# Transposes of the identity between the first score maxima, and the negated maxima of head 0 turned before three groups of head 1

## The chip, the cores and the metric

The kernel runs on all 8 cores of one Trainium2 chip, one program on every core with other data. The cores do not talk to each other. The metric is the device time in microseconds (us) of the slowest core, so a change helps only if it helps the core that happens to end last.

## What is computed

A transformer block on `x` of shape (2, 1024, 512): normalisation, causal attention with 32 query heads and 8 key/value heads of 16 values each, a projection and a residual, then a second normalisation and a gated feed-forward layer of 1376 inner values, also with a residual.

```python
x = x + attn(layernorm(x))      # q, k rotated; softmax(q k^T / 4, causal) v; then @ Wo.T
x = x + ffn(layernorm(x))       # (silu(x Wg^T) * (x Wu^T)) @ Wd^T
```

## The kernel before, in words

Each core takes one of the two sequences and a quarter of its rows as queries (256 rows), and computes keys and values of all 1024 rows itself. TensorE (PE), VectorE (DVE), ScalarE (ACT), GpSimd (POOL) and the queue that issues transfers (SP) each run their own list of instructions in the order in which the code is written. They meet at semaphores only. No scheduler reorders anything.

The stages of TensorE's list are: transposes of `x` with transposes of the identity between them (`keep_warm`, L1052, whose output nobody reads), the key, query and value projections up to about 41.5 us on core 0, the attention over 8 key/value heads up to about 171 us, the output projection, and the feed-forward layer.

The attention of one key/value head `n` serves its four query heads together. It first needs the maximum of each row of scores, and then computes the scores again, transposed, with the negated maximum added, so that ScalarE can take the exponential straight away. The pieces are:

- `max_scores(n, g)` (L1113): the raw scores of 128 query columns of group `g` (7 down to 0) against 128·(g+1) keys, one or two matmuls with a contraction over 51 rows. They go to PSUM banks 0 to 3: groups 7 to 4 take two banks each, alternating between banks 0, 1 and 2, 3; groups 3 to 0 take one each. Ahead of them TensorE waits on `max_read` until VectorE has read what last lay in those banks.
- `max_unit` on VectorE (L899): adds the mask and takes the row maxima of one group, in the same order, head by head.
- `split_neg_max(n)` on GpSimd (L536 to L544): five small operations that write the negated maxima of a head as three parts in bf16.
- `turn(n, b)` on TensorE (L1131): turns these parts into three rows, for `b` of 0 and 1, four matmuls each, into a ring of three banks (4 to 6). `neg_rows` on ScalarE (L689) copies them into `q_stack`.
- `exp_scores(n, e)` (L1147, with the mask on the diagonal in L1153), for `e` of 0 to 10: the scores for the exponentials, into the same ring; ScalarE takes the exponential (L682) and so frees a ring bank.
- `times_values(n, j)` (L1177, and L1183 for the last head): probabilities times values.

Inside the loop over heads, `MAX_AFTER` sets which maxima stand beside which `exp_scores`: groups 3 to 0 of the next head in steps 0 to 2 and groups 7 to 4 of the head after it in steps 3, 4, 6 and 8. Ahead of the loop, TensorE therefore computes all eight groups of head 0 and groups 7 to 4 of head 1, and then calls `turn(0, b)`, which waits for `split_neg_max(0)`:

```python
            for g in range(ST - 1, -1, -1):
                for _ in max_scores(0, g):
                    pass
            for g in range(ST - 1, ST // 2 - 1, -1):
                for _ in max_scores(1, g):
                    pass
            for b in range(2):
                turn(0, b)
```

Of the kernel before, what the change touches and what calls it, by code (L numbers as in the profile page):

```python
# [26 lines left out]
P = 128  # L27
# [5 lines left out]
ST = SEQ // P  # L33
# [62 lines left out]
def half_of(n):  # L96

    return HALF * ((n // 2) % 2)


def slot_of(n):

    return n // 4 * 2 + n % 2
# [30 lines left out]
def max_at(n, g):  # L134

    return ST * n + ST - 1 - g


def max_banks(g, i):

    return (2 * (i % 2), 2) if g >= ST // 2 else (i % 4, 1)


def max_room(i):

    def banks(j):
        return max_banks(ST - 1 - j % ST, j % ST)
    b0, nb = banks(i)
    for j in range(i - 1, -1, -1):
        c0, nc_ = banks(j)  # L150
        if b0 < c0 + nc_ and c0 < b0 + nb:
            return j + 1
    return 0


def build(nc, x_keys, x_own, wqkv_t, wo_t, wgu_t, wd_t, cos_t, sin_t, masks, v_rows, out):

    with ExitStack() as ctx:
# [3 lines left out]
        def sb(name, shape, dt=F32, scope=ctx):  # L162
            return scope.enter_context(nc.sbuf_tensor(name, shape, dt))

        ps = ctx.enter_context(nc.psum_tensor("banks", [P, 8, CHUNK], F32))
# [9 lines left out]
        y_ps = [ps[:, s, :] for s in (0, 1)]  # L175
        o_last = [ps[:, s, 0:P] for s in (7, 3)]
        xt2_ps = [[ps[:, s, 0:HID // 2] for s in pair] for pair in ((2, 7), (4, 5))]
        still_ps = ps[:, 6, 0:P]
        g_ps = [ps[:, s, 0:OWN] for s in (4, 5)]
        u_ps = [ps[:, s, 0:OWN] for s in (6, 7)]  # L180
# [2 lines left out]
        ident = sb("ident", [P, P])  # L183
# [164 lines left out]
        def wait_stack(engine, n):  # L348

            engine.wait_ge(stack_done[n in DVE_STACKS], stack_count(n))  # L350
# [11 lines left out]
        def k_loads(n):  # L362

            return 16 * TERMS * (HALVES if n < 2 else 1)
# [683 lines left out]
        def _(pe):  # L1048
# [51 lines left out]
            def max_scores(n, g):  # L1100

                i = max_at(n, g)
                half, slot = half_of(n), slot_of(n)
                if g == ST - 1:
                    pe.wait_ge(k_in[n], k_loads(n))
                    wait_stack(pe, n)
                if max_room(i):
                    pe.wait_ge(max_read, max_room(i))
                w = P * (g + 1)
                b0 = CHUNK * max_banks(g, ST - 1 - g)[0]  # L1110
                for k0 in range(0, w, CHUNK):
                    k1 = min(w, k0 + CHUNK)
                    mm = pe.matmul(max_ps[:, b0 + k0:b0 + k1], q_stack[half:half + ROWS, n % 2, g * GCOLS:(g + 1) * GCOLS],  # L1113
                                   k_stack[half:half + ROWS, slot, k0:k1], start=True, stop=True)
                    if k1 == w:
                        mm.then_inc(scores_max, 1)
                    yield

            def ring_room(i):
                if i >= ERING:  # L1120
                    pe.wait_ge(ring_read, i - ERING + 1)
                elif i < HALVES:
                    pe.wait_ge(v_copied, 2 * (i + 1))

            def turn(n, b):

                i = RING_AT["turn", n, b]
                ring_room(i)
                pe.wait_ge(neg_split, 5 * (n + 1))
                for g in range(ST // 2):  # L1130
                    mm = pe.matmul(ring_ps[i % ERING][0:NEG_PARTS, g * P:(g + 1) * P], neg_max[:, :, b * ST // 2 + g], ident16[:, :],  # L1131
                                   start=True, stop=True)
                mm.then_inc(ring_filled, 1)
# [69 lines left out]
            def stay_warm(n):  # L1203

                for _ in range(n):
                    pe.transpose(still_ps, ident[:, :], ident[:, :])

            def turn_x2(a):
                pe.wait_ge(xn2_done[a], 1)
                for half in range(2):  # L1210
                    for kk in range(2):
                        k = 2 * half + kk
                        mm = pe.transpose(xt2_ps[a][half][:, kk * P:(kk + 1) * P], xn2[:, a, k * P:(k + 1) * P], ident[:, :])
                    mm.then_inc(x2_turned, 1)
# [22 lines left out]
            for g in range(ST - 1, -1, -1):  # L1237
                for _ in max_scores(0, g):
                    pass
            for g in range(ST - 1, ST // 2 - 1, -1):  # L1240
                for _ in max_scores(1, g):
                    pass
            for b in range(2):
                turn(0, b)
            for n in range(NKV):
                for e in range(NU):
                    exp_scores(n, e, itertools.chain(*(max_scores(n + ahead, g) for ahead, g in MAX_AFTER.get(e, ())
# [19 lines left out]
            for a in range(OT):  # L1267
                turn_x2(a)
# [91 lines left out]
```

## Time and profile before

| | us |
|---|---|
| median of three runs | 233.07 |
| lowest and highest | 232.71, 233.96 |
| the profiled execution | 232.2 |
| its span on the slowest core (core 0) | 230.4 |
| its span on the fastest core (core 1) | 226.7 |
| TensorE busy in the span | 212.0 (92%) |
| VectorE, ScalarE, GpSimd busy | 117.0, 107.4, 82.0 |

The profile is of one execution. Its time is 0.9 us below the median. A span runs from the first to the last instruction of a core; the 1.8 us beside it lie around the program. The mean granted clock of TensorE is a share of full speed, 1.00 for 2.4 GHz and 0.50 for 1.2 GHz. A busy TensorE is not one that runs at full speed: records of matmuls include their latency, and they overlap.

### The profile page before, as it was taken

The page shows a single profiled execution, that of the slowest core. Times are in us where ns is not written, and L with a number is a line of the kernel's source. Part 1 is how long each engine was busy: PE and PEld are TensorE (multiplying, and loading weights), DVE is VectorE, ACT ScalarE, POOL GpSimd, SP SyncE. Part 2 cuts the span into 40 slices and gives each one's busy share as a digit, 9 for nine tenths or more (in the row PEclk, how much of TensorE's full clock was granted, in tenths as well). Part 3 has the DMA queues.
Part 4 walks back from the last instruction along what each step waited for, and adds up shares of the span by engine and source line. Part 5 has one row for each costly group of instructions (what it writes and reads, how often), then busy time and mean ns, then how long its engine had stood idle before and what let it go on. Part 6 is the DMA issues. An engine that isn't in the chain of part 4 may idle for free.

```text
span 230.4 us, 3867 instructions; the slowest of 8 cores (226.7 to 230.4 us)
## 1 busy us (share of the span) xinstructions
PE 212.0 (92%) x1411; PEld 148.4 (64%) x1411; DVE 117.0 (51%) x272; ACT 107.4 (47%) x216; POOL 82.0 (36%) x115
## 2 busy tenths in 40 slices
PE   4589897778999999999999999999986999999994
PEld 4477686446556565474655645456654999999993
DVE  3496784984527237471473715640067264655312
ACT  3497261405436455474554745544354544335111
POOL 8902863540303005531145121460120045674610
PEclk9999999855555555555555555555799799999998
DMA  6992025787530000815318420174060034100002
GB/s 165 275 329 73 4 74 107 153 143 155 101 93 4 0 0 12 212 53 118 113 24 161 138 91 3 38 162 121 0 182 1 3 91 119 32 0 3 0 0 91
DMA packets 21426, 19.84 MB, mean 86 GB/s; under 512 B 2656, under 2 KB 16736, under 8 KB 21408
## 3 DMA queue, kind: packets, MB, share of 16 engines
q1 hardware_dynamic: 21408, 19.60, 34.0%
q8 instruction: 11, 0.18, 0.3%
q14 instruction: 7, 0.06, 0.1%
HBM read 16.45 MB, written 1.57 MB: 78 GB/s over the span
## 4 chain that ended last, share of the span: by engine, by line
PE 82%; DVE 7%; DMA 3%; issue 3%; ACT 2%; POOL 1%; SPq 1%
PE banks L1147 21%; PE banks L1177 15%; PE banks L1277 14%; PE banks L1289 7%; PE banks L1113 6%; PE banks L1195 4%; PE banks L1131 3%; DMA x_in<-in_x_keys 3%; PE banks L1153 2%; PE banks L1059 2%; DVE x_in L880 1%; PE banks L1087 1%; POOL x_in L500 1%; PE banks L1183 1%; PE banks L1052 1%
## 5 line engine op out<-in xcount | busy, mean ns | idle before, releaser
L899 DVE CUSTOM_DVE_ANT_0 masked<-banks,mask 128x1024 bf16<-128x1024 f32 (+3 forms) x64 | 46.8, 756 | 47.5 <-PE banks L1113 47.4
L682 ACT ACTIVATE probs<-banks 128x512 f32<-128x512 f32 (+3 forms) x88 | 43.8, 518 | 54.8 <-PE banks L1153 49.8
L1147 PE MATMUL banks<-q_stack,k_stack 51*128 51x512 f32 (+1 forms) x96 | 59.1, 653 | 0.7 <-ACT q_stack L689 0.7
L1113 PE MATMUL banks<-k_stack,q_stack 51*128 51x512 f32 (+2 forms) x96 | 43.8, 567 | 2.5 <-DVE maxima L899 2.5
L1147 PEld LDWEIGHTS banks<-q_stack,k_stack 51*128 51x128 f32 x96 | 27.5, 295 | 27.8 <-ACT probs L682 19.5
L1177 PE MATMUL banks<-probs,v_all 128*32 128x256 f32 (+7 forms) x448 | 38.0, 446 | 0.0
L1113 PEld LDWEIGHTS banks<-k_stack,q_stack 51*128 51x128 f32 x96 | 24.3, 302 | 6.4 <-DVE maxima L899 4.5
L1277 PE MATMUL banks<-xn_hi,up_hi 128*128 128x256 f32 (+1 forms) x88 | 25.4, 288 | 0.0
L1277 PE MATMUL banks<-xn_lo,up_hi 128*128 128x256 f32 (+1 forms) x88 | 25.2, 287 | 0.0
L1277 PE MATMUL banks<-xn_hi,up_lo 128*128 128x256 f32 (+1 forms) x88 | 25.1, 286 | 0.0
L577 POOL TENSOR_TENSOR wd_lo<-wd_raw,wd_hi 128x512 fp32r<-128x512 f32 (+1 forms) x11 | 15.0, 1369 | 16.2 <-ACT wd_hi L717 15.5
L1153 PE MATMUL banks<-hidden,mask 64*128 64x128 bf16 x64 | 20.4, 319 | 0.0
L575 POOL CAST wd_hi<-wd_raw 128x512 fp32r<-128x512 f32 (+1 forms) x8 | 9.7, 1208 | 29.8 <-PE banks L1289 29.8
L536 POOL TENSOR_SCALAR neg_max<-maxima 128x8 bf16<-128x8 f32 x8 | 2.2, 279 | 42.6 <-DVE maxima L899 42.5
L1277 PEld LDWEIGHTS banks<-xn_hi,up_hi 128*128 128x128 f32 (+1 forms) x88 | 17.0, 194 | 0.4
L1277 PEld LDWEIGHTS banks<-xn_lo,up_hi 128*128 128x128 f32 (+1 forms) x88 | 17.0, 193 | 0.4
L1277 PEld LDWEIGHTS banks<-xn_hi,up_lo 128*128 128x128 f32 (+1 forms) x88 | 17.0, 193 | 0.0
L1177 PEld LDWEIGHTS banks<-probs,v_all 128*32 128x32 f32 x448 | 11.3, 144 | 8.6 <-issue 2.5
L965 DVE TENSOR_TENSOR up_lo<-up_raw,up_hi 128x1024 fp32r<-128x1024 f32 (+1 forms) x11 | 13.2, 1201 | 5.2 <-ACT up_hi L708 5.1
L1153 PEld LDWEIGHTS banks<-hidden,mask 64*128 64x128 bf16 x64 | 8.9, 139 | 9.3 <-issue 7.1
L1035 DVE TENSOR_TENSOR prod<-banks,gate 128x256 f32<-128x256 f32 (+1 forms) x11 | 4.7, 424 | 18.8 <-PE banks L1277 10.0
L566 POOL TENSOR_TENSOR wo_lo<-wo_raw,wo_hi 128x512 fp32r<-128x512 f32 x4 | 5.1, 1265 | 23.4 <-ACT wo_hi L713 23.4
(137 smaller groups left out, 348.4 us busy)
## 6 DMA issues: line engine op xcount, KB each, us to landing
up_raw<-in_wgu_t SPq DMA_DIRECT2D x10, 512.0 KB, 6.7
wd_raw<-in_wd_t SPq DMA_DIRECT2D x10, 256.0 KB, 3.3
x_in<-in_x_keys SPq DMA_DIRECT2D x8, 256.0 KB, 7.0
q_rows<-q_rows_dram SPq DMA_DIRECT2D x12, 128.0 KB, 3.6
k_stack<-k_parts SPq DMA_DIRECT2D x18, 64.0 KB, 2.4
w_raw<-in_wqkv_t SPq DMA_DIRECT2D x1, 1024.0 KB, 10.7
wo_raw<-in_wo_t SPq DMA_DIRECT2D x4, 256.0 KB, 3.2
w_raw<-in_wqkv_t SPq DMA_DIRECT2D x2, 256.0 KB, 8.2
```

The source lines that it names most:

```text
L575: pool.tensor_copy(wd_hi[0:r, s, :], raw).then_inc(wd_hi_done, 1)
L577: pool.tensor_tensor(wd_lo[0:r, s, :], raw, wd_hi[0:r, s, :].bitcast(F32), ALU.subtract).then_inc(wd_lo_done, 1)
L682: act.activation(probs[:, (NS * n + j) % PRING, at:at + cols], ring_ps[i % ERING][:, 0:cols], ACT.Exp, scale=SCALE).then_inc(ring_read, 1)
L899: dve.tensor_tensor_reduce(masked[:, i % MRING, 0:w], max_ps[:, b0:b0 + w], mask[:, SEQ - w:], 1.0, NEG, ALU.add, ALU.max, maxima[:, n % 2 ...
L965: dve.tensor_tensor(up_lo[:, s, :, :, 0:r].rearrange("p w k c -> p (w k) c"), up_raw[:, i % URAW, :, :, 0:r].rearrange("p w k c -> p (w k) ...
L1113: mm = pe.matmul(max_ps[:, b0 + k0:b0 + k1], q_stack[half:half + ROWS, n % 2, g * GCOLS:(g + 1) * GCOLS], k_stack[half:half + ROWS, slot, ...
L1147: mm = pe.matmul(ring_ps[i % ERING][:, at:at + cols], k_stack[half:half + ROWS, slot, t * P:(t + 1) * P], q_stack[half:half + ROWS, n % 2, ...
L1153: mm = pe.matmul(ring_ps[i % ERING][:, at:at + GCOLS], mask[half:half + HALF, SEQ - P:], hidden[half:half + HALF, :], start=False, stop=True)
L1177: mm = pe.matmul(o_ps[rows, GR * t:].rearrange("p (g r) -> p g r", r=GR), v, head, start=(t == 0), stop=(t == ST - 1), skip_group_check=True)
L1195: mm = pe.matmul(y_ps[a], o[:, pair, a * P:(a + 1) * P], w[:, pair, :], start=(pair == 0 and p == 0), stop=False, skip_group_check=True)
L1277: mm = pe.matmul(bank[0:r, :], b[:, s, w, k, 0:r], x[:, k, :], start=(k == 0 and p == 0), stop=(k == KT - 1 and p == 2))
L1289: mm = pe.matmul(y_ps[a], h[0:r, i % 2, a * P:(a + 1) * P], w[0:r, s, :], start=False, stop=(i == IT - 1 and p == 2), skip_group_check=True)
```

## The change

Nothing is removed, and all other engines keep their instructions and order. TensorE's list gets 60 transposes of the 128x128 identity, written to bank 7, where nobody reads them: five after each of head 0's eight groups (40), twelve after group 7 of head 1, and eight after `turn(0, 1)`. Groups 6, 5 and 4 of head 1 move behind the two `turn` calls and the eight transposes.

```diff
+        first_ps = ps[:, 7, 0:P]
...
+            def fill_rows(n):
+
+                for _ in range(n):
+                    pe.transpose(first_ps, ident[:, :], ident[:, :])
+
...
             for g in range(ST - 1, -1, -1):
                 for _ in max_scores(0, g):
                     pass
-            for g in range(ST - 1, ST // 2 - 1, -1):
+                fill_rows(5)
+            for _ in max_scores(1, ST - 1):
+                pass
+            fill_rows(12)
+            for b in range(2):
+                turn(0, b)
+            fill_rows(8)
+            for g in range(ST - 2, ST // 2 - 1, -1):
                 for _ in max_scores(1, g):
                     pass
-            for b in range(2):
-                turn(0, b)
```

On TensorE, where the value transposes (L1097 before, L1098 now) end and head 0's maxima begin (L1113, now L1114), it stood before:

```order
L1097 MATMUL banks<-ident,x_in 128x128 x8
L1113 MATMUL banks<-k_stack,q_stack 128x512 x3
L1113 MATMUL banks<-k_stack,q_stack 128x384
L1113 MATMUL banks<-k_stack,q_stack 128x512
L1113 MATMUL banks<-k_stack,q_stack 128x256
```

and now:

```order
L1098 MATMUL banks<-ident,x_in 128x128 x8
L1114 MATMUL banks<-k_stack,q_stack 128x512 x2
L1212 MATMUL banks<-ident 128x128 x5
L1114 MATMUL banks<-k_stack,q_stack 128x512
L1114 MATMUL banks<-k_stack,q_stack 128x384
L1212 MATMUL banks<-ident 128x128 x5
```

Five transposes (L1212) now stand behind groups 7 and 6 of head 0, as behind the six groups after them.

On TensorE, from group 7 of head 1 to the first scores for exponentials (L1147, now L1148), with the turns of the negated maxima in L1131 (now L1132), it stood before:

```order
L1113 MATMUL banks<-k_stack,q_stack 128x512 x3
L1113 MATMUL banks<-k_stack,q_stack 128x384
L1113 MATMUL banks<-k_stack,q_stack 128x512
L1113 MATMUL banks<-k_stack,q_stack 128x256
L1113 MATMUL banks<-k_stack,q_stack 128x512
L1113 MATMUL banks<-k_stack,q_stack 128x128
L1131 MATMUL banks<-ident,neg_max 3x128 x8
L1147 MATMUL banks<-q_stack,k_stack 128x512
```

and now:

```order
L1114 MATMUL banks<-k_stack,q_stack 128x512 x2
L1212 MATMUL banks<-ident 128x128 x12
L1132 MATMUL banks<-ident,neg_max 3x128 x8
L1212 MATMUL banks<-ident 128x128 x8
L1114 MATMUL banks<-k_stack,q_stack 128x512
L1114 MATMUL banks<-k_stack,q_stack 128x384
L1114 MATMUL banks<-k_stack,q_stack 128x512
L1114 MATMUL banks<-k_stack,q_stack 128x256
L1114 MATMUL banks<-k_stack,q_stack 128x512
L1114 MATMUL banks<-k_stack,q_stack 128x128
L1148 MATMUL banks<-q_stack,k_stack 128x512
```

The turn stands behind one group of head 1 instead of four, and three groups, with their waits for VectorE, now stand between the turn and the first scores for exponentials.

## Rows read from the trace of the kernel before

**Rows 1.** Cores view: span and mean granted clock of the slowest and fastest core.
```profile
core 0: 230.4 us, clock 0.730
core 1: 226.7 us, clock 0.744
```

**Rows 2.** The page's 40 slices of 5.8 us: TensorE busy and granted clock, in tenths.
```profile
PE   4589897778999999999999999999986999999994
PEclk9999999855555555555555555555799799999998
```

**Rows 3.** TensorE on core 0 by stretch: us, busy (x), granted clock, DMA.
```profile
41.51:44.64 3.13, 1.82 (x8) 1.00 0.52 107
44.64:48.05 3.41, 2.78 (x7) 0.50 1.02 172
```

**Rows 4.** TensorE's timeline, core 0: start, length, what, idle before it.
```profile
41.51 1.10 PE L1113 MATMUL banks<-k_stack,q_stack 51*128 51x512 f32 x4
...
47.57 1.93 PE L1113 MATMUL banks<-k_stack,q_stack 51*128 51x512 f32 x4 [0.59 <-DVE maxima L899]
50.08 1.91 PE L1113 MATMUL banks<-k_stack,q_stack 51*128 51x512 f32 x4 [0.58 <-DVE maxima L899]
51.92 1.02 PE L1131 MATMUL banks<-ident,neg_max 128*3 128x128 bf16 x8
53.67 0.79 PE L1147 MATMUL banks<-q_stack,k_stack 51*128 51x512 f32 x1 [0.73 <-ACT q_stack L689]
54.26 0.62 PE L1113 MATMUL banks<-k_stack,q_stack 51*128 51x512 f32 x1
...
60.44 1.01 PE L1131 MATMUL banks<-ident,neg_max 128*3 128x128 bf16 x8
...
74.17 1.01 PE L1131 MATMUL banks<-ident,neg_max 128*3 128x128 bf16 x8
```

**Rows 5.** VectorE's timeline, core 0: readings of the maxima groups.
```profile
42.24 1.22 DVE L899 CUSTOM_DVE_ANT_0 masked<-banks,mask 128x1024 bf16<-128x1024 f32 x1 [0.28 <-PE banks L1113]
...
47.69 0.28 DVE L899 CUSTOM_DVE_ANT_0 masked<-banks,mask 128x128 bf16<-128x128 f32 x1
...
49.94 1.09 DVE L899 CUSTOM_DVE_ANT_0 masked<-banks,mask 128x896 bf16<-128x896 f32 x1
...
54.92 0.69 DVE L899 CUSTOM_DVE_ANT_0 masked<-banks,mask 128x512 bf16<-128x512 f32 x1 [2.06 <-PE banks L1113]
```

**Rows 6.** GpSimd's timeline, core 0: the last work ahead of the negated maxima, and these.
```profile
48.21 1.03 POOL L358 CAST q_stack<-q_rows 51x1024 fp32r<-51x1024 f32 x1 [1.90 <-DMA q_rows<-q_rows_dram]
49.34 0.24 POOL L536 TENSOR_SCALAR neg_max<-maxima 128x8 bf16<-128x8 f32 x1
...
50.55 0.23 POOL L544 TENSOR_SCALAR neg_max<-max_rest 128x8 bf16<-128x8 f32 x1
```

**Rows 7.** ScalarE's timeline, core 0: the copies of the turned rows.
```profile
52.55 1.06 ACT L689 ACTIVATE q_stack<-banks 3x512 fp32r<-3x512 f32 x2 [7.04 <-PE banks L1131]
```

**Rows 8.** TensorE's timeline at the start, core 0: whole-array transposes.
```profile
1.54 2.82 PE L1052 MATMUL banks<-ident 128*128 128x128 f32 x12 [1.54 <-POOL ident L486]
...
15.78 1.12 PE L1059 MATMUL banks<-ident,xn 128*128 128x128 f32 x4
...
17.33 0.63 PE L1059 MATMUL banks<-ident,xn 128*128 128x128 f32 x4
17.79 0.49 PE L1052 MATMUL banks<-ident 128*128 128x128 f32 x3
```

**Rows 9.** TensorE on core 0, stretch before its second fall.
```profile
174.30:177.76 3.46, 1.40 (x9) 1.00 0.00 0
```

**Rows 10.** TensorE on core 1, about the same work: no fall.
```profile
172.72:176.13 3.41, 1.75 (x14) 1.00 0.00 0
```

**Rows 11.** TensorE's timeline, core 0, last head, just after the clock is back.
```profile
164.25 0.49 PE L1147 MATMUL banks<-q_stack,k_stack 51*128 51x512 f32 x1
164.59 0.23 PE L1153 MATMUL banks<-hidden,mask 64*128 64x128 bf16 x1
```

## The prediction

> **What bounds the kernel now.** I read the cores view first. All eight cores run the same program, yet the slowest spans 230.4 us and the fastest 226.7, and the slower one has the lower mean clock [rows 1]. The slices of the page come next, busy and clock one above the other [rows 2]. TensorE is busy nine tenths or more from slice 16 to slice 31, and in nearly the whole of that the granted clock stands at 0.5. So the attention loop is bound by TensorE at 1.2 GHz, and one head of it takes 13.73 us (the turns of head 1 start at 60.44, those of head 2 at 74.17 [rows 4]). The clock is worth far more here than any single wait.
>
> Where it falls is in the windows of core 0: 1.00 up to 44.64 us, 0.50 from there on [rows 3]. The stretch ahead of the fall starts at 41.51 with the first maxima of head 0. These are matmuls over 51 of the 128 rows, and VectorE sets their pace: TensorE's records fill 1.82 of 3.13 us. At the fall nothing else is new. The page shows the clock back only near slice 28, when the projections over the whole array come in.
>
> The timelines give the wait chain of the stage that the change touches. VectorE starts on the first group at 42.24 and reaches the last one of head 0 at 47.69, done at about 47.98 [rows 5]. GpSimd could not have used it sooner: its cast of `q_rows` waits for a transfer and runs to 49.24, and the five negating steps run from 49.34 to 50.78 [rows 6]. TensorE then is still in group 4 of head 1, so the turn starts at 51.92 [rows 4]. ScalarE copies the turned rows until 53.61 [rows 7], and the scores for the exponentials start at 53.67 [rows 4]. Those 12.2 us from 41.51 to 53.67 are the stage.
>
> **The transposes, their price.** At the high clock four transposes start within 0.46 us (17.33 to 17.79 [rows 8]), 0.115 us each. At the low clock twelve take 2.82 us [rows 8]; less the latency of the last, that is 0.22 us each. The 60 new ones cost TensorE 6.9 us high or 13 us low.
>
> Do such transposes hold the clock up? The granted clock is recorded as 1.00 from the start of the trace, but the durations say otherwise: four transposes take 1.12 us at 15.78 and four take 0.63 us at 17.33 [rows 8], the ratio of the two levels. TensorE had done nothing but transposes before that. So they raised the clock, and I take it that they hold it.
>
> The Trainium skill, page "TensorE: Matmul & The Clock Gate", section "Part 4: PE-mode transpose", says that transposes do not count as work for the clock gate, and so would not bring the full clock. By that rule the clock falls at about 44.6 us as before, and the 60 transposes run at the low level. This is rival three below; the trace does not agree with the rule, by the 1.12 and 0.63 us.
>
> **What they do to head 0's maxima.** High, four 512-column maxima take 1.10 us [rows 4], which makes 0.23 us each after the latency; head 0 has 4608 columns, 9 such units, 2.1 us. Forty transposes add 4.6. Changing between matmuls over 51 rows and whole-array work has a price as well: after projections the first 512-column matmul holds the next one back 0.34 us (164.25 to 164.59 [rows 11]) instead of 0.23, so 0.11 per change, and I take the same for the way back: 16 changes, 1.8 us. That makes 8.5 us of TensorE against the 5.7 us that VectorE takes (42.24 to 47.98). TensorE becomes the pace from group 3 on, and the last reading ends near 49.8 instead of 47.98. If changes cost nothing, it ends near 48.2. Most of this is covered by GpSimd's cast until 49.24: the negated parts are ready between 50.8 and 51.4, against 50.78.
>
> **The turn.** Group 7 of head 1 (0.46 and a change) and twelve transposes (1.4 and a change) follow the last five. In the late case TensorE is through at 52.0 and the turn starts there, 0.1 later than before; in the early case it waits for GpSimd until 50.9 and gains 1.0. The eight small matmuls cost 1.02 us low and about 0.55 high. `q_stack` is ready at 52.4 to 53.5, against 53.61. Reordering gives this step up to 1.1 us, and nothing for certain.
>
> **What stands behind it.** Then come eight transposes (0.9 us and a change), to 52.5 or 53.6, and groups 6, 5 and 4 of head 1. Groups 6 and 4 share banks 2 and 3. Group 6 takes about 0.45 to be computed, 0.3 to reach VectorE, 1.09 to be read [rows 5]; only then may group 4 be written, 0.3 more. The scores for exponentials are queued behind this wait on TensorE. They start near 54.7 in the early case and near 55.8 in the late one, against 53.67: 1.0 to 2.1 us later. Before, these three groups were read while TensorE waited for GpSimd and ScalarE anyway, and VectorE even stood idle for 2.06 us ahead of group 3 [rows 5]. That slack is gone. Now VectorE has 1.09 us and two shorter readings for the moved groups, then groups 3 to 0, and the first steps of head 0 hold back for it.
>
> **What the high clock gives back.** Whatever part of head 0 still runs high is done faster. A scores matmul after a change costs 0.59 low (53.67 to 54.26 [rows 4]) and 0.34 high. But as long as VectorE paces the maxima among those steps, little comes of it. I put it at 0 to 1 us. The step sum is thus 0 to 2.1 us later, and I take 1.4: the changes of shape are measured, so the late case is the nearer one.
>
> **Whether the clock survives head 0.** This decides everything. From the last new transpose on, TensorE's list is maxima and scores over 51 rows with waits for VectorE for some 4 us; the first `times_values`, which fills the array, comes only after step 5. It is the kind of work in which the clock fell at 44.64 [rows 3]. For work on the whole array two stretches bracket the case: 1.40 us of records in 3.46 ahead of a fall on core 0 [rows 9], and 1.75 in 3.41 without one on core 1 [rows 10]. The stretch that fell in rows 3 had 1.82 us in 3.13, more than the one that held, but over 51 rows. So work over 51 rows with gaps does not carry the clock, and the start of head 0 is just that. I expect the fall between 53 and 59 us, at a different point of head 0 on each core, and after it the loop as before: 100 us at full busy did not bring the clock back [rows 2].
>
> **Sum.** Against the profiled execution: 232.2 + 1.4 = 233.6. That execution lies 0.9 below the median, so on the median it is 233.07 + 1.4 = 234.5. Some core meets the worst placing of the late rise and of the second fall in either kernel (3.7 us between slowest and fastest core [rows 1]), which blurs this by about a microsecond.
>
> **Rival one, the clock lasts (faster).** Mechanism: the transposes bridge the waits, and head 0 is dense enough from its first step. At the high clock a step such as scores then mask takes 0.34 instead of 0.59, a factor 0.58, so a head takes 8.0 instead of 13.7 us. If the clock lasts up to head 6 on all cores, seven heads save 40 us: 234.5 - 40 = 195. If it lasts for one head more than I think on the slowest core, 234.5 - 5.7 = 229. The place is the first 4 us after the new transposes. It decides from the point at which all eight cores keep the clock there, since one core that loses it sets the old time. For it: once up in the last head, the clock stayed up [rows 11, 2], though with projections between. Against it: rows 3.
>
> **Rival two, all covered.** The transposes fit TensorE's waits, the turn comes early and the high start of head 0 pays for the three moved groups. Time: 232.5 to 233.6, say 233.1. For it speaks that GpSimd's start at 49.34 hangs on a transfer, not on TensorE. Against it speaks the bank wait of group 4, which no clock shortens.
>
> **Rival three, the clock falls within the stage.** Sixty transposes at 0.22 are 13.2 us, the maxima of the stage at the low clock 6.7 (7936 columns, 15.5 units of 0.43, from 54.26 [rows 4] less its latency), the turn 1.0, some 18 changes 2.7; these 24 us stand for a stage of 12.2, less 1.5 for its high start: 10 us more, 244. It would show as a fall at 44.6 again.
>
> **Chances.** The forecast, clock up through the stage and lost in head 0, 0.62, with a range of its own from 233.6 to 236; all covered 0.17; the clock lasts on all cores 0.13; the fall within the stage or another cost of that size 0.08. The range of 232.0 to 236.5 takes in the forecast and the covered case. About 0.5% (1.2 us) is what a measurement can tell from no change. A third of the forecast's chance and nearly all of rival two lie within it: same 0.35, faster 0.13, slower 0.52.
>
> **What would show it.** The granted clock of core 0 should read 1.00 from 44.6 to about 53 and 0.50 from 59 on. The turn should start between 50.9 and 52.0, and the first scores between 54.7 and 55.8, with TensorE waiting for VectorE's maxima ahead of group 4. The turns of head 1 should start near 61.8 and each later head keep its 13.7 us. I am wrong if a head takes 8 us on every core, if the fall is at 44.6, or if the first scores start before 54.

## The result, and the profile after

The changed kernel takes 236.42 us (median of 4, 235.23 to 238.4), the kernel before takes 233.51 us (median of 4, 232.71 to 234.45) beside it. The ratio is 1.0127, with a 95% interval from 1.0067 to 1.0187. The profiled execution took 236.03 us. The change makes the kernel slower by about 1.3%, on the forecast side, but by twice the forecast amount (2.9 instead of 1.4 us). That is inside the forecast range by less than 0.1 us (its upper end is 236.5), and above the range of 233.6 to 236 that the forecast itself had. Where single cores lose the clock in some executions only, the intervals leave these executions out, and the text gives the spans instead.

The cores view of the changed kernel, slowest and fastest core, answers to [rows 1]:

```profile
core 0: 234.3 us, clock 0.752
core 7: 207.6 us, clock 0.873
```

Seven cores span 228.5 to 234.3 us. Core 7 is 19 us faster than the fastest core in [rows 1]; that one was not foreseen. It is not all the change's doing: of 384 spans of the kernel before that were taken beside the experiments (8 cores, 48 executions) three are 204.5, 206.0 and 206.1 us, while the slowest core of each of these three executions took 230.1 us or more. The slices of the slowest core, 5.9 us each, answer to [rows 2]:

```profile
PE   4589889998999999999999999999996999999994
PEclk9999999999555555555555555555599799999999
```

The clock now stays up two slices longer than before, and comes back one slice later. Between these two points the loop looks the same. TensorE on core 0 by stretch (us, busy, clock, DMA), to be read against [rows 3]:

```profile
41.00:44.60 3.60, 3.60 (x22) 1.00 0.57 119
44.60:50.00 5.40, 5.40 (x33) 1.00 0.78 145
50.00:53.00 3.00, 3.00 (x26) 1.00 0.63 121
53.00:56.00 3.00, 2.16 (x14) 1.00 1.05 207
56.00:58.08 2.08, 2.04 (x11) 1.00 0.68 115
58.08:61.50 3.42, 3.24 (x17) 0.50 0.07 12
```

There is no fall at 44.6 us. TensorE has no gap from the first maxima to 53 us; then 2.16 us of records in 3.00, and the clock is gone at 58.08. On the other cores it falls between 56.0 and 59.9 us.

TensorE's timeline of core 0 through the stage, against [rows 4]:

```profile
40.71 0.70 PE L1114 MATMUL banks<-k_stack,q_stack 51*128 51x512 f32 x2
41.34 0.76 PE L1212 MATMUL banks<-ident 128*128 128x128 f32 x5
42.04 0.67 PE L1114 MATMUL banks<-k_stack,q_stack 51*128 51x512 f32 x2
42.64 0.77 PE L1212 MATMUL banks<-ident 128*128 128x128 f32 x5
...
49.91 0.73 PE L1114 MATMUL banks<-k_stack,q_stack 51*128 51x512 f32 x2
50.57 1.53 PE L1212 MATMUL banks<-ident 128*128 128x128 f32 x12
52.03 0.61 PE L1132 MATMUL banks<-ident,neg_max 128*3 128x128 bf16 x8
52.57 1.09 PE L1212 MATMUL banks<-ident 128*128 128x128 f32 x8
53.59 1.01 PE L1114 MATMUL banks<-k_stack,q_stack 51*128 51x512 f32 x4
55.45 0.56 PE L1114 MATMUL banks<-k_stack,q_stack 51*128 51x512 f32 x2 [0.84 <-DVE maxima L900]
55.85 0.45 PE L1148 MATMUL banks<-q_stack,k_stack 51*128 51x512 f32 x1
...
62.07 1.01 PE L1132 MATMUL banks<-ident,neg_max 128*3 128x128 bf16 x8
```

VectorE's and GpSimd's timelines of core 0 at the same place, against [rows 5, 6]:

```profile
49.32 0.29 DVE L900 CUSTOM_DVE_ANT_0 masked<-banks,mask 128x128 bf16<-128x128 f32 x1 [0.52 <-PE banks L1114]
...
54.30 1.09 DVE L900 CUSTOM_DVE_ANT_0 masked<-banks,mask 128x896 bf16<-128x896 f32 x1 [2.39 <-PE banks L1114]
```

```profile
47.72 1.03 POOL L359 CAST q_stack<-q_rows 51x1024 fp32r<-51x1024 f32 x1 [2.20 <-DMA q_rows<-q_rows_dram]
49.79 0.24 POOL L537 TENSOR_SCALAR neg_max<-maxima 128x8 bf16<-128x8 f32 x1 [1.04 <-DVE maxima L900]
```

The stage began 0.80 us earlier on this core than in the profile before (40.71 against 41.51), so its steps are compared by their distance from the first maximum. The cores of one profile differ as much in that start (40.32 to 41.80 us before, 40.13 to 41.52 after), so it is not counted as an effect. On all eight cores of the changed kernel the first three distances agree within 0.02 us; the fourth hangs on where the clock falls and lies between 20.68 and 21.87. Before, the four lie within 0.3 us.

| from the first maximum, us | before, core 0 | after, core 0 |
|---|---|---|
| last reading of head 0's maxima ends | 6.46 | 8.90 |
| turn starts | 10.41 | 11.32 |
| first scores start | 12.16 | 15.14 |
| turn of head 1 starts | 18.93 | 21.36 |

VectorE now waits for TensorE ahead of the last group of head 0 (0.52 us), and GpSimd waits 1.04 us for VectorE, where before it went from its cast into the negating steps. The turn waits for nothing that the records show: TensorE itself is last. Between turn and first scores there were 1.75 us, now there are 3.82. VectorE stands idle for 2.39 us ahead of group 6, reads it for 1.09 us, and TensorE waits 0.84 us for that before it may write group 4.

From the turn of head 1 on the loop keeps its pace (a head takes 13.74 us, 62.07 to 75.81, and the next 14.69, in turn, as in the kernel before), until the clock returns: at 170.72 us on core 0, at 164.10 before. In the profile before, the last whole set of projections in the loop ran at the high level (0.40 us a matmul); now it runs at the low one (0.63 us). So the 3.9 us between the two spans (234.3 and 230.4) are 1.63 us in place at the turn of head 1 and about 2.2 us at the return of the clock.

### The profile page after: what moved, and what is told of

Its sections match the earlier page's. It is cut to its first block, busy times and chain, and to the rows that moved or that the text cites. A ratio compares the mean times of both kernels' runs of the same rounds, so it can differ in the third digit from the quotient of the medians.

```text
span 234.3 us, 3987 instructions; the slowest of 8 cores (207.6 to 234.3 us)
## 1 busy us (share of the span) xinstructions
PE 217.5 (93%) x1471; PEld 152.5 (65%) x1471; DVE 116.8 (50%) x272; ACT 107.4 (46%) x216; POOL 82.0 (35%) x115
## 4 chain that ended last, share of the span: by engine, by line
PE 82%; DVE 8%; DMA 3%; issue 3%; ACT 2%; POOL 1%; SPq 1%
PE banks L1148 20%; PE banks L1178 15%; PE banks L1288 14%; PE banks L1300 7%; PE banks L1114 6%; PE banks L1196 4%; PE banks L1212 3%; PE banks L1132 3%; DMA x_in<-in_x_keys 3%; PE banks L1154 2%; DVE stats L808 1%; DVE x_in L881 1%; PE banks L1088 1%; PE banks L1184 1%; POOL x_in L501 1%
## 5 line engine op out<-in xcount | busy, mean ns | idle before, releaser
L1148 PE MATMUL banks<-q_stack,k_stack 51*128 51x512 f32 (+1 forms) x96 | 58.7, 648 | 0.0
L1148 PEld LDWEIGHTS banks<-q_stack,k_stack 51*128 51x128 f32 x96 | 27.3, 291 | 27.2 <-ACT probs L683 19.5
L1114 PE MATMUL banks<-k_stack,q_stack 51*128 51x512 f32 (+2 forms) x96 | 41.9, 536 | 1.1 <-DVE maxima L900 1.0
L1114 PEld LDWEIGHTS banks<-k_stack,q_stack 51*128 51x128 f32 x96 | 22.3, 278 | 4.3 <-DVE maxima L900 1.9
L1178 PEld LDWEIGHTS banks<-probs,v_all 128*32 128x32 f32 x448 | 11.3, 144 | 8.6 <-issue 2.5
```

Of the source, the lines that this page charges most:

```text
L1148: mm = pe.matmul(ring_ps[i % ERING][:, at:at + cols], k_stack[half:half + ROWS, slot, t * P:(t + 1) * P], q_stack[half:half + ROWS, n % 2, ...
L1178: mm = pe.matmul(o_ps[rows, GR * t:].rearrange("p (g r) -> p g r", r=GR), v, head, start=(t == 0), stop=(t == ST - 1), skip_group_check=True)
```

## The experiments

All kernels before that were timed beside these lie between 232.55 and 233.56 us in the median. A trace exists of one execution of each kernel; of the others the text has the span and the mean clock of each core.

**Transposes alone.** The order of the kernel before, with the transposes added.

```diff
             for g in range(ST - 1, -1, -1):
                 for _ in max_scores(0, g):
                     pass
+                fill_rows(5)
             for g in range(ST - 1, ST // 2 - 1, -1):
                 for _ in max_scores(1, g):
                     pass
+            fill_rows(12)
             for b in range(2):
                 turn(0, b)
+            fill_rows(8)
```

> The 60 transposes of the changed kernel, with groups 6 to 4 of head 1 back ahead of them and of the turn: 5 after each group of head 0, then all four groups of head 1, 12 transposes, the turn, 8 transposes. Theory A (the loss is made of two terms, the pace of the transposes and the bank wait of the moved groups): the bank wait goes, but the turn now stands behind the four groups and the twelve, so the first scores start 15 to 17 us after the first maximum (15.1 in the changed kernel, 12.2 in the kernel before). Head 1's readings are over by then, so head 0 runs denser, and on some cores the clock stays up into the heads; those cores span 205 to 225 us, while the slowest loses the clock between 48 and 56 us and spans 233 to 236. Theory B (the loop can't hold the high clock, however it is entered): all cores 231 to 237.

Measured: 236.23 us (median of 6, 234.89 to 238.57). The cores view of one execution:

```profile
core 0: 200.4 us, clock 0.949
core 1: 203.9 us, clock 0.933
core 2: 204.2 us, clock 0.904
core 3: 204.6 us, clock 0.917
core 4: 233.1 us, clock 0.756
core 5: 222.5 us, clock 0.813
core 6: 222.0 us, clock 0.813
core 7: 199.6 us, clock 0.949
```

The time is as expected, the cores are faster than expected: in 30 of 48 spans (8 cores, 6 executions) a core took under 210 us. In one execution seven cores took 200.5 to 205.3 us, core 4 took 234.6, and the time was 236.41. In the execution shown, cores 1 and 3 kept the clock from the first maxima to 116 and 117 us. The other six lost it at 52.4 to 54.5 us and had it back at 56.7 to 59.2; core 4 lost it again at 61.3 and stayed low. So the transposes do far more for the clock than the time shows, and one core hides it. In the changed kernel only 1 span of 40 (8 cores, 5 executions) was under 210 us, so the move of the turn undoes most of what the transposes bring. That it does so by putting groups 6 to 4 and their wait for VectorE right ahead of head 0 fits the places of the falls, but is argued and not shown.

With the transposes there, the move costs nothing up to the first scores. TensorE's timeline of core 1, which kept the clock, first maximum at 40.78 us:

```profile
54.99 0.61 PE L1132 MATMUL banks<-ident,neg_max 128*3 128x128 bf16 x8
56.55 0.49 PE L1148 MATMUL banks<-q_stack,k_stack 51*128 51x512 f32 x1
```

The first scores start 15.77 us after the first maximum, where the changed kernel needs 15.14. On the six cores that lost the clock it takes 17.3 to 18.7 us, more than the expected 15 to 17.

**Move alone.** The order of the changed kernel, without any of the 60 transposes.

```diff
-                fill_rows(5)
...
-            fill_rows(12)
...
-            fill_rows(8)
```

> The new order of the maxima and the turn, without any transposes. Theory A: the turn starts when the negated maxima are there (about 9.4 us after the first maximum instead of 10.4), but the three moved groups wait on the bank in low clock, so the first scores start about 13.2 us after the first maximum, 1.0 later than before; the clock falls within 4 us of the first maximum on every core as before. Time 234.0 to 235.0, ratio 1.003 to 1.007. Rival (the order is a gain and only the transposes cost): the first scores start 0.5 to 1 us earlier than before, 232.5, ratio 0.997.

Measured: 234.13 us (median of 7), ratio 1.0068, interval 1.0017 to 1.0118, as expected. TensorE's timeline of core 4, the slowest:

```profile
50.42 1.01 PE L1132 MATMUL banks<-ident,neg_max 128*3 128x128 bf16 x8 [2.21 <-POOL neg_max L545]
51.37 1.75 PE L1114 MATMUL banks<-k_stack,q_stack 51*128 51x512 f32 x4
53.67 0.90 PE L1114 MATMUL banks<-k_stack,q_stack 51*128 51x512 f32 x2 [0.55 <-DVE maxima L900]
54.37 0.73 PE L1148 MATMUL banks<-q_stack,k_stack 51*128 51x512 f32 x1
```

and TensorE by stretch on the same core, up to its fall and behind it:

```profile
40.79:42.84 2.05, 1.12 (x6) 1.00 0.70 146
42.84:46.25 3.41, 3.25 (x8) 0.50 0.98 156
```

The turn now starts 8.7 to 9.6 us after the first maximum, 0.8 to 1.7 earlier than before, and it is GpSimd that it waits for. But turn to first scores takes 3.95 us instead of 1.75, and the first scores come 0.5 to 1.4 us later than before. By itself this part costs 0.7%. The clock falls at 42.8 to 45.3 us on all cores. The only difference from the changed kernel is the transposes, and there it lasts to 56.0 us or longer on all eight: they do hold the clock.

**Head 0 bridged.** The changed kernel, and whole-array work in the waits of head 0's steps too: transposes of the identity into bank 7 while nothing is accumulated there, and behind step 4 matmuls of the identity that write to columns of that bank which nobody reads.

```diff
+            LOOP_FILL = [(4, 5, 3, 2, 3, 2, 1, 1, 0, 0, 0), (0,) * NU]
+            def fill_loop(n, e):
+                for _ in range(LOOP_FILL[min(n, 1)][e]):
+                    if n == 0 and e < 5:
+                        pe.transpose(loop_ps, ident[:, :], ident[:, :])
+                    else:
+                        pe.matmul(loop_ps, ident[:, :], ident[:, :], start=False, stop=False, skip_group_check=True)
...
                     exp_scores(n, e, ...)
+                    if e < 2 or n == 0:
+                        fill_loop(n, e)
```

> The changed kernel, and whole-array work also inside head 0's steps: 4, 5, 3, 2 and 3 transposes after steps 0 to 4 and 2, 1 and 1 fp32 matmuls of the identity after steps 5 to 7. Theory A (the clock is lost in head 0 only because its first steps are work over 51 rows with waits, and the loop holds the clock once it is dense): the clock stays up past head 0 on all or nearly all cores, a head takes 9.1 to 9.4 us instead of 13.7 or 14.7 there, and the median span falls by 10 to 25 us; cores lose it later at different heads, the slowest still spans 215 to 235. Theory B (head 0 is not special, the loop can't hold the clock): it falls by 60 us on every core, the added work costs 1 to 3 us, 237 to 240.

Measured: 243.6 us (median of 6). Three cores of the profiled execution kept the clock to 118 or 120 us and took 202.7 to 205.0 us. Five lost it at 55.7 to 57.9 us and took 239 to 242. The time is 7 us above that of the changed kernel, and the extra work that now ran at the low level accounts for it: on these five cores the turn of head 1 starts 28.6 to 29.8 us after the first maximum instead of 20.7 to 21.9. Both theories missed: the median span did not fall, and not every core lost the clock. The falls come at the end of groups 6 to 4 or up to 2 us behind it, with little or none of the added work ahead of them, so these groups are the likely weak stretch.

**The whole loop bridged.** The order of the kernel before, 1 to 4 transposes after each group, and work in all heads.

```diff
-                fill_rows(5)
+                fill_rows((2, 2, 2, 2, 2, 4, 3, 3)[g])
...
+            for g in range(ST - 1, ST // 2 - 1, -1):
+                for _ in max_scores(1, g):
+                    pass
+                fill_rows((1, 4, 4, 4)[g - 4])
+            fill_rows(2)
...
+            LOOP_FILL = [(4, 5, 3, 2, 3, 2, 1, 1, 0, 0, 0), (1, 2, 0, 0, 0, 1, 0, 1, 0, 0, 0), (1, 3, 0, 0, 0, 2, 1, 0, 0, 0, 0)]
```

> The order of the kernel before; 2 to 4 transposes after each group of head 0 and 1 to 4 after each of head 1's, 2 ahead of the turn and 8 after it, the work of e3 in head 0, and in the later heads one or two fp32 matmuls of the identity after steps 0, 1, 5 and 7, more in the last two heads, where the maxima run out. Theory A: the clock stays up on all cores through most of the attention, heads take 9 to 9.6 us, and the time is 203 to 215. Theory B: 236 to 242.

Measured: 268.94 us (median of 4, 246.71 to 269.74), a clear miss for the time under both theories. Yet in the profiled execution seven cores took 206.4 to 212.4 us:

```profile
core 2: 206.4 us, clock 1.000
core 3: 212.4 us, clock 0.960
core 4: 244.9 us, clock 0.781
```

Core 4 lost the clock at 79.7 us and did not get it back before 178.7. Its loop, loaded with more work at the low level, is slower than before. Core 3 lost it at 49.1 us, in the stage itself, and had it back at 59.3. The loop can hold the clock; all eight cores have to.

**Denser, and the wait for x2.** Two kernels that add transposes into the free bank of the ring, ahead of the scores of a step, where the first matmul overwrites them. The second also fills the wait ahead of the transposes of x2, the rows that the second normalisation gives.

```diff
                 ring_room(i)
...
+                for _ in range(RING_FILL[n][e]):
+                    pe.transpose(ring_ps[i % ERING][:, 0:P], ident[:, :], ident[:, :])
...
+            stay_warm(14)
             for a in range(OT):
                 turn_x2(a)
```

> Order of the kernel before, whole-array transposes in the waits of the maxima (3 or 4 after each group of head 0, 3 to 5 after each of head 1's groups 7 to 4, 2 ahead of the turn, 8 behind it), whole-array work in head 0 as in e4_loop_bridged, and in heads 1 to 7 more than there: transposes into the empty bank of the ring ahead of the scores of steps 2 to 5 (6 a head in even heads, 3 in odd ones) and more behind the late steps of heads 6 and 7. In e4_loop_bridged core 3 lost the clock at 49.1 us and core 4 at 79.7 us while six others kept it to about 151 us. Theory (how much of TensorE's time is filled with work over the whole array decides): all eight cores keep the high clock from the first maxima to about 150 us; spans 208 to 214, time 212. The added work costs each core some 3 us against the 207.7 of e4_loop_bridged. Rival (a core loses the clock by chance, however dense the work is): some core falls at any point, its span 245 to 255, time about 250, and the other cores 209 to 213.

> e5_loop_denser with one thing more: 14 transposes of the identity ahead of the transposes of x2, in TensorE's 2 us wait for the normalized rows. In e4_loop_bridged five cores lost the clock there for 3.4 us, at 154 to 158 us. Theory: no dip at 154 to 158 us, the eight transposes of x2 take about 1.1 instead of 1.8 us, and every core is 1 to 2 us faster than in e5_loop_denser; time 210.5. Rival (the dip is hidden behind transfers, or the transposes stand in the way of those of x2): spans within 0.5 us of e5_loop_denser, or 0.5 us more.

Measured: 248.38 us (median of 11, 220.21 to 262.8) and 256.2 us (median of 8, 218.67 to 278.47). The rival came true for the time: in all but one execution of either kernel some core lost the clock in the loop. The cores that kept it took 215 to 218 us, so the added work cost 8 us and not 3. But the falls are not spread over the loop. Most spans of slow cores come in three groups: 260 to 262, 246 to 248 and 225 to 231 us. The profiled executions show the last two, with falls at 104.8 us (one core of each kernel) and at 132.5 and 132.8 us (two cores of the second). The first group probably loses the clock earlier; no trace has it. TensorE's timeline at x2, on core 0 of the first and then on core 4 of the second of these kernels:

```profile
164.66 1.78 PE L1222 MATMUL banks<-ident,xn 128*128 128x128 f32 x8 [2.06 <-ACT xn L772]
```

```profile
161.04 1.69 PE L1210 MATMUL banks<-ident 128*128 128x128 f32 x14
163.26 1.09 PE L1222 MATMUL banks<-ident,xn 128*128 128x128 f32 x8 [0.53 <-ACT xn L772]
```

The dip there is gone, and the eight transposes of x2 take 1.09 us instead of 1.78. The best cores gained little: 215.4 against 215.6 us, so here the second expectation's rival was right.

**Two per group.** The changed kernel with two transposes behind each group instead of five.

```diff
-                fill_rows(5)
+                fill_rows(2)
```

> The changed kernel with two instead of five transposes behind each of head 0's groups, the rest of the change kept. In the changed kernel VectorE has read the last group of head 0 8.9 us after the first maximum (before: 6.5) and the first scores start 15.1 us after it (before: 12.2). Theory (TensorE's pace with five transposes holds head 0's maxima up, and the turn behind them): the last reading ends 6.6 to 7.3 us after the first maximum, the turn starts 9.7 to 10.4 us after it, the first scores 13.1 to 13.9 us; time 234.5 to 235.3. Rival (the wait of group 4 for the banks of group 6 is the whole of the rise): the first scores start 14.8 us or more after the first maximum, time 236.0 to 236.5. The clock should still fall between 50 and 60 us, on some cores earlier than in the changed kernel.

Measured: 236.46 us (median of 6), ratio 1.0165, interval 1.0135 to 1.0196: not faster than the changed kernel, against the expectation. Seven cores lost the clock inside the stage, at 44.2 to 47.9 us, and on core 1 the twelve transposes then took 2.82 us and the eight 1.97. On core 5 it lasted to 48.7 us; VectorE's timeline there:

```profile
47.87 0.29 DVE L900 CUSTOM_DVE_ANT_0 masked<-banks,mask 128x128 bf16<-128x128 f32 x1 [0.19 <-PE banks L1114]
```

It starts 6.49 us after the first maximum (41.38) and ends 6.78 us after it, where five per group need 8.90: at the high clock, three transposes a group cost 2.1 us of pace. First scores come 14.25 us after it on this core, between theory and rival, and 15.7 to 17.2 us after it on the other seven; the twelve transposes took 2.82 us, the low level, on this core too, so this distance doesn't split cleanly. What the run shows is the pace, and that two per group do not carry the clock through the stage. The clock also rose again on all eight cores, at 52.1 to 56.4 us, in or just behind the twelve transposes, the turn and the eight, and fell once more at 56.3 to 59.8 us.

**The weak places.** If falls come from certain stretches, filling just these should stop them.

```diff
-            RING_FILL = [(0, ...), (0, 0, 1, 0, 1, 0, 0, 0, 1, 0, 0), (0, 0, 2, 1, 2, 1, 0, 0, 0, 0, 0), ...]
+            RING_FILL = [(0, ...), (0, 0, 0, 0, 0, 0, 0, 0, 1, 3, 3), (0, 0, 0, 0, 0, 0, 0, 0, 1, 2, 2), ...]
```

> As e6_denser_and_x2, but the transposes ahead of the scores are moved to where cores lost the clock there. In all executions of e5_loop_denser and e6_denser_and_x2 the slow cores come in three groups only: spans of about 260, 247 and 226 to 230 us, falls near 77 to 81, 101 to 105 and 129 to 132 us. The first two are the ends of head 1 and head 3 (steps 8 to 10, where no work was added), the third the early steps of head 6. Now there are 1, 3, 3 transposes ahead of the scores of steps 8, 9, 10 of heads 1, 3, 5 and 6, and 1, 2, 2 in heads 2, 4 and 7, none in steps 2 to 5 of heads 1 to 5, and 3, 2, 3, 2, 1, 1 in steps 2 to 7 of head 6. Theory (what is filled in just these places decides): no core loses the clock between 41 and 150 us, spans 215 to 219, time 218. Rival (which core falls is chance, and the places mean nothing): half of the executions or more have a core above 225, as in e6_denser_and_x2, where it was 7 of 8; time 230 to 262.

> e8_weak_places with one more transpose ahead of the scores of steps 2, 4, 6, 8, 9 and 10 in each of heads 1 to 7, 42 more in all. Theory: the clock is held by every core in every execution, and the 42 cost 0.115 us each, 4.8 us, where TensorE is the bound: spans 219.5 to 223.5, time 223. If e8_weak_places already holds the clock everywhere, this is the price of the margin. Rival (the clock falls at other places once the first are filled): single cores above 225.

Measured: the first took 223.49 us (median of 7). In five of seven executions no core lost the clock, going by spans and mean clocks, and the time was 221.9 to 224.7 us, ratio 0.9558, interval 0.9511 to 0.9604; in the other two it was 264.8 and 279.6 us. So neither theory nor rival held as written. The falls at 104.8 and 132.5 us did not occur in the profiled one, one of the two; one core fell at 83.82 us. The second took 239.74 us (median of 7, 238.84 to 248.11), as its rival said: with 42 more transposes one or more cores fell in every execution, in the profiled one at 109.3 and 134.3 us. TensorE by stretch in that kernel, on core 0 ahead of its fall and behind it, and then on core 7 at the same place without one:

```profile
105.85:109.26 3.41, 3.41 (x32) 1.00 0.97 260
109.26:112.67 3.41, 3.41 (x28) 0.50 0.05 14
```

```profile
104.90:108.30 3.40, 3.40 (x31) 1.00 0.96 217
```

TensorE is busy throughout in both. A reader of the busy rows cannot see which core will fall. What the falls have in common is their place in the code. The traces of the five kernels with work throughout the loop, up to this one, show eight falls between 60 and 150 us. Six come at step 1 of head 2, 4 or 6, with steps 10, 0 and 1 across the end of an odd head in the stretch ahead: 79.7 us in the whole loop bridged, 104.8 in the two denser ones, 83.8 in the weak places, 109.3 and 134.3 here. The other two, 132.5 and 132.8, stand in steps 2 to 5 of head 6. Work was added ahead of step 10 in the last two kernels only, and in none ahead of step 0; one to three matmuls stand behind each of steps 0 and 1. The place does not decide alone: other cores of the same executions pass it with the same work and keep the clock.

**Evenly through the loop.** So nearly the same work as in the weak places, with transposes ahead of steps 0 and 1 as well.

```diff
-            RING_FILL = [(0, ...), (0, 0, 0, 0, 0, 0, 0, 0, 1, 3, 3), (0, 0, 0, 0, 0, 0, 0, 0, 1, 2, 2), ...]
+            RING_FILL = [(0, ...), (1, 0, 0, 0, 0, 0, 0, 0, 1, 3, 2), (2, 1, 0, 0, 0, 0, 0, 0, 1, 2, 2), ...]
```

> As e8_weak_places, with the ring's transposes spread over the start of the heads too: 2 ahead of the scores of step 0 and 1 ahead of step 1 in heads 2, 4, 6 and 7, 1 ahead of step 0 in heads 1, 3 and 5; step 10 gets 2 instead of 3 in heads 1, 3, 5 and 6; head 6 gets 2, 2, 2, 2, 1, 1 in steps 2 to 7 instead of 3, 2, 3, 2, 1, 1; head 7 two more at its end. In e8_weak_places one core fell at 83.8 us, which is step 1 of head 2, where nothing stood ahead of the scores. Theory (only a stretch with too little whole-array work loses the clock, wherever it is): every core holds it to the last head in every execution; 8 more transposes at 0.115 us, up to 0.9 us; spans 219 to 222, time 222.5. Rival (what is added only shifts the weak place, as e9_weak_and_more lost the clock near 105 to 109 and 131 to 134 us in all its executions): in a third of the executions or more a core is above 227.

Measured: 226.22 us (median of 6, 224.79 to 227.61) against 233.56, ratio 0.9684, interval 0.9628 to 0.974. In the profiled execution no core lost the clock between 17 and 221 us, and in all six executions the 48 spans lie between 221.3 and 225.8 us, with mean clocks of 0.970 or more. The slices and the slowest core:

```profile
PEclk9999999999999999999999999999999999999999
```

```profile
core 4: 224.6 us, clock 1.000
```

This version beats both kernels in every execution. It is 3.7 us over the expected time, and pays for its clock: a head takes 11.3 to 12.8 us, against the 9.1 to 9.5 us of core 7 of the changed kernel while its clock was up. Between the two lies what a better placing of less work could bring; that was not tried. That the even placing is what made the difference is likely, since it fills the place where six of eight falls came, but not shown: no fall in six executions against falls in two of seven can be chance, and these two kernels were timed on different chips.

## Why the prediction was right, and where it was not

**Bound by TensorE at 1.2 GHz, the clock worth more than any wait:** right, though the nines of [rows 2] stand in slices 10 to 28, counted from 0, and not in 16 to 31. Holding the clock on all cores gave 3.2% in spite of the added work, and single cores took 199.6 to 206.4 us, 10 to 13% less than the slowest of [rows 1].

**Transposes hold the clock:** right, and now shown by taking them away: 42.8 to 45.3 us without, 56.0 to 59.9 with. The price of 0.115 us each at the high level fits (from the first of twelve to the turn it is 1.46 us, 50.57 to 52.03, a change included), and 2.82 us for twelve at the low level came again. The Trainium skill, page "TensorE: Matmul & The Clock Gate", section "Part 4: PE-mode transpose", says that transposes do not count as work for the clock gate. The pair of runs disagrees for these transposes, by 45.3 against 56.0 us; the records name them MATMUL like any other and do not show whether they ran in the transpose mode of that section. Rival three, a fall within the stage, did not come.

**Head 0's maxima:** the mechanism was right (TensorE becomes the pace), the size was not. The term of the sum that was mis-sized is the change of shape between maxima and transposes. I took 0.11 us each way from one row, 1.8 us for 16. In the timeline after, the five transposes of 0.575 us hold the next maxima back 0.70 us (41.34 to 42.04), and the 896 columns of group 6, 0.40 us by 0.23 per 512, take until 42.64, 0.60 us. That is 0.12 one way and 0.20 the other, 2.6 us for 16. The last reading came 8.90 us after the first maximum where 8.3 was forecast, and the first maxima of head 1 are 0.7 us later than the 8.5 us of the sum.

**The turn:** 11.32 us after the first maximum, forecast 9.4 to 10.5. TensorE is the last one, as in the late case, and the 0.8 us beyond it are the changes of shape again. Up to 1.1 us and nothing for certain was forecast for the reordering; without transposes the turn gained 0.8 to 1.7.

**What stands behind it:** 3.82 us from turn to first scores, forecast 3.8 in the late case, with the wait for the banks of group 6 where it was said to be (0.84 us). The split is now measured both ways. Without transposes the move costs 2.2 us here (3.95 against 1.75) and gives back 0.8 to 1.7 at the turn. With them, at the high clock, it costs 2.3 (3.82 against 1.56) and gives back 2.9 (11.32 against 14.21), so in the stage the transposes are the larger loss: alone they put the first scores 3.6 us later at the high clock, the move alone 0.5 to 1.4.

**What the high clock gives back:** 0.55 us on core 0 (2.98 later at the first scores, 2.43 at the turn of head 1), inside 0 to 1. Over the eight cores it is 0.04 to 1.23, by where the clock falls.

**The clock falls in head 0, between 53 and 59 us:** 56.0 to 59.9 us, at another point on each core; seven falls are inside the forecast and core 6's is 0.9 us late. The comparison by records ahead of a fall ([rows 3, 9, 10]) carried less than it seemed: with 42 more transposes a core fell behind 3.41 us of records in 3.41. The step behind the fall, that the loop then runs as before because 100 us at full busy did not bring the clock back, held on seven cores and failed on core 7, and so as a general statement. TensorE by stretch on core 7 of the changed kernel, around the return of its clock and its second fall:

```profile
73.10:76.52 3.42, 3.42 (x25) 0.50 0.01 2
76.52:80.00 3.48, 3.48 (x45) 1.00 0.00 0
117.47:120.88 3.41, 3.05 (x40) 1.00 0.13 50
120.88:124.29 3.41, 3.19 (x23) 0.50 0.00 0
```

The clock came back inside the loop with no whole-array projections near, and held for 44 us. I had read one trace in which it did not return, and taken that for a rule. It did not hurt the forecast, since seven cores stayed low.

**The sum:** 1.4 us forecast, 2.9 measured. In the steps of the stage it was 2.43, of which 0.8 are the changes of shape that the sum lacked; in the profiled execution another 2.2 are the return of the clock, one set of projections later than in the profile before. That was priced at about a microsecond of blur. That 236.42 still lies inside the range of 232.0 to 236.5, by 0.08 us, owes something to luck: a total of twice the forecast rise has no room left in it. How much of the late return is in the medians is open: the stage alone (2.43) would make most of their difference.

**Rival one** was the right thing to look for: the clock lasting is worth 30 us on a core. Its condition, all eight cores, decided as said, and it was not met by the change. Its price of a head at the high level was too low: 9.1 to 9.5 us on core 7, where 8.0 was forecast from the factor of one step.

## What to carry to other kernels

On a program over eight cores, read the spans of all cores and not only the time: a change that makes seven cores some 11% faster and leaves one behind reads as a loss. Work that fills waits to keep TensorE's clock paid here only where it held the clock on all eight cores; partial cover cost more than none (236 to 269 us against 233), since it runs at the low level wherever the clock is lost. And price a change of matmul shape in both directions, from rows of both.

## What the runs showed of the hardware that was not expected

- The clock can return in the middle of the loop, on single cores of the same program: at 76.52 us on core 7 above, after 20.5 us at the low level, and at 56.7 to 59.2 us on six cores with the transposes alone. What brings it back there, where 100 us at full busy on core 0 did not, stays open.
- The loop of the kernel before can carry the high level for some 60 us, with nothing added in it: cores 1 and 3 with the transposes alone, from the first scores to 116 and 117 us.
- Going from transposes back to maxima costs 0.12 us and from maxima to transposes 0.20 us at the high clock (41.34 to 42.64 us).
- Adding 42 transposes to a loop that held the clock in five executions of seven made it lose the clock in all seven, at full busy records. Both falls in its trace, at 109.3 and 134.3 us, come at the place of the other kernels' falls, across the end of an odd head. Why more work made them more frequent was not settled. With 8 more transposes instead, spread to that place too, the clock held in six executions of six.
